# Keys, values and queries projected in transposed layout and placed as operand rows by DMA, in a two-layer attention and mixing kernel

**Profile.** The page is one execution under the profiler, slowest core; times in us unless marked ns, Lnnn a source line. Parts: engine busy times, 40 slices in busy tenths (PEclk is TensorE's granted clock), DMA queues, the critical chain, the costliest instruction groups (busy, mean ns, idle before and its releaser), DMA issues. The chain is left out here.

```text
span 927.0 us, 13699 instructions
## 1 busy us (share of the span) xinstructions
PE 786.1 (85%) x5179; PEld 342.5 (37%) x5179; DVE 709.3 (77%) x1299; ACT 566.8 (61%) x1062; POOL 165.8 (18%) x219
## 2 busy tenths in 40 slices
PE   3388999898999899999989999898858988966878
PEld 3332233322224222223422222222145656755666
DVE  2199878799887889988779999993046769858756
ACT  3712867888886888888698888888831221010132
POOL 2500023000001300001220000005123324543200
PEclk9755999999999999999999999999987989978889
DMA  8802000011100002010000000000000000000001
GB/s 307 262 2 80 13 1 1 2 43 42 72 1 2 1 1 85 7 66 2 2 1 2 2 2 1 1 2 2 1 1 0 1 1 0 1 1 0 1 0 46
DMA packets 18027, 24.50 MB, mean 26 GB/s; under 512 B 2972, under 2 KB 16424, under 8 KB 17960
## 3 DMA queue, kind: packets, MB, share of 16 engines
q1 hardware_dynamic: 17528, 23.40, 7.4%
q10 hardware_dynamic: 432, 0.20, 0.1%
HBM read 22.35 MB, written 1.05 MB: 25 GB/s over the span
## 5 line engine op out<-in xcount | busy, mean ns | idle before, releaser
L847 DVE TENSOR_REDUCE max_part<-p_ring 128x1 f32<-128x512 f32 x768 | 470.3, 682 | 38.0 <-PE p_ring L617 35.5
L759 ACT ACTIVATE probs<-p_sc 128x512 f32<-128x512 f32 (+1 forms) x832 | 434.3, 600 | 92.0 <-PE p_sc L649 91.9
L649 PE MATMUL p_sc<-q_t,k_t 64*128 64x512 bf16 (+1 forms) x832 | 255.2, 385 | 54.2 <-ACT probs L759 50.9
L617 PE MATMUL p_ring<-k_t,q_t 64*128 64x512 bf16 (+1 forms) x1024 | 265.4, 351 | 7.5 <-issue 4.4
L669 PE MATMUL p_pv<-probs,v_aug 128*32 128x512 f32 (+1 forms) x1664 | 223.3, 609 | 0.1
L649 PEld LDWEIGHTS p_sc<-q_t,k_t 64*128 64x128 bf16 (+1 forms) x832 | 64.8, 95 | 330.4 <-ACT probs L759 267.1
L617 PEld LDWEIGHTS p_ring<-k_t,q_t 64*128 64x128 bf16 x1024 | 69.4, 95 | 53.3 <-DVE max_part L847 36.5
L453 POOL TENSOR_TENSOR max_split<-neg_max,zeros 128x16 bf16<-128x16 f32 x16 | 3.6, 223 | 338.8 <-DVE neg_max L857 338.8
L1477 DVE TENSOR_TENSOR_SCAN states<-w_all,states,kv_in 128x256 f32<-128x256 f32 x64 | 48.6, 831 | 0.3
L669 PEld LDWEIGHTS p_pv<-probs,v_aug 128*32 128x32 f32 (+1 forms) x1664 | 32.8, 108 | 41.3 <-issue 31.3
L1119 PE MATMUL bank<-mixed,w_t 128*128 128x256 f32 x128 | 33.9, 412 | 9.1 <-issue 9.1
(11 more groups left out here) (172 smaller groups left out, 790.1 us busy)
## 6 DMA issues: line engine op xcount, KB each, us to landing
mask<-in_mask_Bx1xSxS_ff_dram SPq DMA_DIRECT2D x4, 1601.0 KB, 9.1
ctx_nat<-in_ctx_dram SPq DMA_DIRECT2D x4, 1536.0 KB
probs<-in_mask_Bx1xSxS_ff_dram SPq DMA_DIRECT2D x1, 1601.0 KB, 17.1
w_nat<-in_mask_Bx1xSxS_ff_dram SPq DMA_DIRECT2D x1, 1601.0 KB, 20.5
x_bat<-in_x_dram SPq DMA_DIRECT2D x4, 256.0 KB
x_nat<-in_x_dram SPq DMA_DIRECT2D x1, 1024.0 KB
out_dram<-o_nat SPq DMA_DIRECT2D x4, 256.0 KB, 2.1
q_t<-max_t SPq DMA_DIRECT2D x32, 6.0 KB
```

The costliest lines, as they stand in the source:

```text
L617: mm = pe.matmul(out[:, at:at + s1 - s0], q_t[rows, u, h, lt * P:(lt + 1) * P], k_t[rows, u, s0:s1], start=True, stop=not masked)
L649: mm = pe.matmul(out, k_t[rows, u, t * P:t * P + r], q_t[rows, u, heads, :], start=True, stop=not masked)
L759: act.activation(probs[0:r, t_buf(u, t), score_tile(j), :], p_sc[0:r, e % SCORE_BUFFERS, :], ACT.Exp).then_inc(exp_done, 1)
L847: ins = dve.tensor_reduce(max_part[:, lt, half, hh, k:k + 1], sc, AX.X, ALU.max)
```

**Timings so far.**

| what | value |
|---|---|
| time, median of 3 | 926.52 us (925.32 to 926.89) |
| the profiled execution | 928.78 us, its span 927.0 us |
| TensorE (PE) busy | 786.1 us, 85% |
| TensorE weight loads (PEld) | 342.5 us, 37% |
| VectorE (DVE) busy | 709.3 us, 77% |
| ScalarE (ACT) busy | 566.8 us, 61% |
| GpSimd (POOL) busy | 165.8 us, 18% |
| DMA | 24.50 MB in 18027 packets |

**Computes.**

```python
def attention_layer(hidden_state, encoder_hidden_state, encoder_attention_mask, Wq, bq, Wk, bk, Wv, bv, Wo, bo, gamma, beta):
    # H = 256, NH = 32, KVH = 8, HD = 8, GROUPS = 4; b = 4, l = 256, s = 1601
    q = hidden_state @ Wq + bq
    k = encoder_hidden_state @ Wk + bk
    v = encoder_hidden_state @ Wv + bv
    q = q.reshape(b, l, KVH, GROUPS, HD).transpose(0, 2, 3, 1, 4)
    k = k.reshape(b, s, KVH, HD).transpose(0, 2, 1, 3)
    v = v.reshape(b, s, KVH, HD).transpose(0, 2, 1, 3)
    scores = jnp.einsum('bkgld,bksd->bkgls', q, k) * scale
    scores = scores + encoder_attention_mask[:, :, None, :, :]
    attn = jax.nn.softmax(scores, axis=-1)
    out = jnp.einsum('bkgls,bksd->bkgld', attn, v)
    out = out.transpose(0, 3, 1, 2, 4).reshape(b, l, H)
    x = out @ Wo + bo + hidden_state
    return layer_norm(x) * gamma + beta
...
```

**Modification.** Weights take the stationary side of the projections, so that queries, keys and values come out with channels on the partitions. The columns of Wk are loaded in the order of the operands, those of Wq are permuted once on GpSimd; biases become columns and are added by ScalarE as it empties the projection. The split into three bf16 terms works on this layout in place (on VectorE for batch 0, on GpSimd for the others), and 24 transfers for each unit copy rows of the terms to their rows of q_t and k_t. Only the values are turned back by TensorE (13 transposes for each batch). q_aug, k_aug, the copies of repeated terms and their transposes are gone, and with them 10 of 25 users of p_ring for each batch; the matmuls contract over the used rows alone (48 or 51 of 64).

```diff
-CTX_ROUNDS, KV_ROUNDS = -(-ST // 2), -(-ST // 4)
-PREP = ([("ctxT", n, "act") for n in range(CTX_ROUNDS)] + [("xT", 0, "act"), ("q", 0, "dve")]
-        + [("kv", n, "dve") for n in range(KV_ROUNDS)])
-for _u in range(UNITS):
-    PREP += [("qT", _u, "act"), ("kT", 2 * _u, "act"), ("kT", 2 * _u + 1, "dve")]
-PREP_ACT = sum(r[2] == "act" for r in PREP)
-PREP_DVE = len(PREP) - PREP_ACT
-BEFORE_UNITS = len(PREP) - 3 * UNITS
-
-
-def emptied(n):
-
-    return sum(r[2] == "act" for r in PREP[:n]), sum(r[2] == "dve" for r in PREP[:n])
+CTX_ROUNDS, KV_ROUNDS, VT_ROUNDS = -(-ST // 2), -(-S // BANK), -(-ST // 8)
+PREP = [("xT", 0), ("ctxT", 0), ("ctxT", 1), ("q", 0), ("ctxT", 2), ("kv", 0), ("ctxT", 3), ("ctxT", 4), ("kv", 1),
+        ("ctxT", 5), ("ctxT", 6), ("kv", 2), ("kv", 3), ("vT", 0), ("vT", 1)]
+PREP_AT = {step: n for n, step in enumerate(PREP)}
+CTX_USED = PREP_AT["ctxT", CTX_ROUNDS - 1] + 1
+PLACED = 2 * 2 * TERMS * 16
...
 TURN, LEAD = 8, 14
 EXP_LAG, MAX_LAG = 1.5, 1.5
-PREP_START, PREP_EVERY = 12, 6
+PREP_START, PREP_EVERY = 12, 5
...
+        add(UNIT * (g + 1) + 2.1, "split_max", b, u, 0)
         add(UNIT * (g + 1) + TURN + 0.6, "turn", b, u, 0)
+        add(UNIT * max(g - 2, UNITS * b - 1) + LEAD + 1 if b else 20 * (u - 1) + 0.1, "place", b, u, 0)
+        add(UNIT * max(g - 2, UNITS * b - 1) + LEAD + 12 if b else 16 + u, "v_copy", b, u, 0)
...
-        for n in range(BEFORE_UNITS):
+        at = split_at = start + LEAD + PREP_START
+        for n, (what, i) in enumerate(PREP):
             add(beside_values(at), "prep", b + 1, 0, n)
+            if what in ("q", "kv"):
+                split_at = max(split_at, at + 4)
+                for k in range(5):
+                    add(split_at, "split", b + 1, 0, (what, 5 * i + k))
+                    split_at += 2
...
-                sp.dma_start(wkv[:, :, 0:KVH * HD], Wk.rearrange("(t p) n -> p t n", p=P)).then_inc(weights_in, 16)
+                for half in range(2):
+                    for j in range(CT):
+                        sp.dma_start(wkv[:, j, 32 * half:32 * (half + 1)].rearrange("p (u d) -> p u d", d=HD),
+                                     Wk[j * P:(j + 1) * P, :].rearrange("p (u half d) -> half p u d", half=2, d=HD)[half]).then_inc(weights_in, 16)
...
+                def place(b, u):
+
+                    g = UNITS * b + u
+                    sp.wait_ge(q_split, 5 * (b + 1))
+                    sp.wait_ge(k_split, 5 * KV_ROUNDS * (b + 1))
+                    if b:
+                        sp.wait_ge(sc_full, E_PER_UNIT * (g - UNITS + 1))
+                        sp.wait_ge(max_done, A_PER_UNIT * (g - UNITS + 1))
+                    j, low = divmod(u, UNITS // CT)
+                    for half in range(2):
+                        for term in range(TERMS):
+                            rows = slice(SPLIT * half + HD * term, SPLIT * half + HD * (term + 1))
+                            at = 32 * half + HD * u
+                            sp.dma_start(k_t[rows, u, 0:S], k_part[at:at + HD, K_PART[term], :]).then_inc(operands_in[u], 16)
+                            at = 32 * (2 * low + half)
+                            sp.dma_start(q_t[rows, u, :, :], q_part[at:at + 32, Q_PART[term], j, :]).then_inc(operands_in[u], 16)
+
                 load_context(0)
                 for b in range(B):
                     sp.dma_start(mask_stage[b], mask[b, 0, :, :].rearrange("(t p) s -> p t s", p=P)).then_inc(mask_staged[b], 16)
-                sp.wait_ge(prep_act, CTX_ROUNDS + 1)
+                sp.wait_ge(k_clear, 1)
+                place(0, 0)
...
+                pool.wait_ge(weights_in, 96)
+
+                pool.tensor_copy(wq_p[:].rearrange("p j (k d g) -> p (j k) d g", k=8, d=HD),
+                                 wq[:].rearrange("p j (k g d) -> p (j k) d g", k=8, d=HD)).then_inc(wq_ready, 1)
...
+                def split(batch, what, step):
+
+                    i, step = divmod(step, 5)
                     k = step // 2
-                    part = block_of(aug, parts.index(k))
+                    if what == "q":
+                        full, part, done, at = q_f[:], q_part[:, k], q_split, 5 * batch
+                    else:
+                        lo, hi = BANK * i, min(BANK * (i + 1), S)
+                        full, part, done, at = kv_t[0:SPLIT, lo:hi], k_part[:, k, lo:hi], k_split, 5 * (KV_ROUNDS * batch + i)
                     if step:
-                        pool.wait_ge(done, 5 * batch + step)
+                        pool.wait_ge(done, at + step)
                     else:
-                        pool.wait_ge(prep_dve, PREP_DVE * batch + (1 + KV_ROUNDS if which else 1))
+                        pool.wait_ge(prep_done, len(PREP) * batch + PREP_AT[what, i] + 1)
+                        for placed in operands_in:
+                            pool.wait_ge(placed, PLACED * batch)
                     if step % 2 == 0:
-                        pool.tensor_copy(part, left(k)).then_inc(done, 1)
+                        pool.tensor_copy(part, full).then_inc(done, 1)
                     else:
-                        pool.tensor_tensor(left(k + 1), left(k), part, ALU.subtract).then_inc(done, 1)
-
-                pool.wait_ge(operands_clear, 4)
-                for kind, batch, u, n in FIRST + STEADY:
-                    if kind == "turn":
+                        pool.tensor_tensor(full, full, part, ALU.subtract).then_inc(done, 1)
...
+                            pe.wait_ge(ctx_loaded, 48 * (batch + 1))
                             for lt in range(LT):
                                 for j in range(CT):
                                     mm = pe.transpose(out[:, j * L + lt * P:j * L + (lt + 1) * P],
                                                       x_bat[:, lt, j * P:(j + 1) * P], ident_f[:])
                         elif what == "q":
-                            pe.wait_ge(prep_act, PREP_ACT * batch + CTX_ROUNDS + 1)
-                            for lt in range(LT):
+                            after("xT", 0)
+                            for jo in range(CT):
                                 for j in range(CT):
-                                    mm = pe.matmul(out[:, lt * C:(lt + 1) * C], x_t[:, j, lt * P:(lt + 1) * P], wq[:, j, :],
+                                    mm = pe.matmul(out[:, jo * L:(jo + 1) * L], wq_p[:, j, jo * P:(jo + 1) * P], x_t[:, j, :],
                                                    start=(j == 0), stop=(j == CT - 1))
                         elif what == "kv":
-                            for t in range(4 * i, min(4 * i + 4, ST)):
-                                r = rows_of(t)
-                                for j in range(CT):
-                                    mm = pe.matmul(out[0:r, (t % 4) * P:(t % 4 + 1) * P], ctx_t[:, j, t * P:t * P + r],
-                                                   wkv[:, j, :], start=(j == 0), stop=(j == CT - 1))
-                        elif what == "qT":
-                            if i == 0:
-                                pe.wait_ge(q_split, 5 * (batch + 1))
-                                pe.wait_ge(q_copied, batch + 1)
-                            for hh in range(GROUPS):
-                                for lt in range(LT):
-                                    pair = q_aug[:, lt, UH * i + 2 * hh:UH * i + 2 * hh + 2, :].rearrange("p h c -> p (h c)")
-                                    at = hh * L + lt * P
-                                    mm = pe.transpose(out_b[:, at:at + P], pair, ident_b[:])
+                            after("ctxT", min(2 * i + 1, CTX_ROUNDS - 1))
+                            lo, hi = BANK * i, min(BANK * (i + 1), S)
+                            for j in range(CT):
+                                mm = pe.matmul(out[:, 0:hi - lo], wkv[:, j, :], ctx_t[:, j, lo:hi], start=(j == 0), stop=(j == CT - 1))
                         else:
-                            if i == 0:
-                                pe.wait_ge(k_split, 5 * (batch + 1))
-                                pe.wait_ge(k_copied, batch + 1)
-                            for t in range(8 * (i % 2), min(8 * (i % 2) + 8, ST)):
-                                r = rows_of(t) + rows_of(t) % 2
-                                at = (t % 8) * P
-                                mm = pe.transpose(out_b[:, at:at + r],
-                                                  k_aug[0:r, t, i - i % 2:i - i % 2 + 2, :].rearrange("p h c -> p (h c)"), ident_b[0:r, 0:r])
+                            after("kv", min(2 * i + 1, KV_ROUNDS - 1))
+                            for t in range(8 * i, min(8 * i + 8, ST)):
+                                r, at = rows_of(t), (t % 8) * SPLIT
+                                mm = pe.transpose(out[0:r, at:at + SPLIT], kv_t[SPLIT:P, t * P:t * P + r], ident_f[SPLIT:P, SPLIT:P])
...
-                def copy_terms(batch, which):
-
```

(106 more changed lines are left out.)

100 lines of the change are left out of this document (37 added, 63 removed).

**Outcome.** The kernel now needs 2.6% more time.

The changed kernel takes 951.81 us (median of 4, 950.61 to 971.44) against 926.44 us for the kernel before, a ratio of 1.0265 (95% interval 1.0246 to 1.0284): 25.4 us slower, where 901 us had been forecast.

What follows compares the result with a forecast made beforehand. Attention was taken to be paced by TensorE and VectorE together, TensorE carrying the excess of prepared batches. From 926.5 us, -24 for these batches, 0 at the start and -2 for batch 0 gave 900.5, likeliest 901 us, range 887 to 918.

Steps and rivals of the forecast that it cites:

- What the prepared batches save: Batches 1 to 3, prepared during attention: less TensorE work and fewer ring users give back 24 us over three batches.
- the 75 us by which batches with preparation are slower: Attention: 11 unit intervals at about 38.8 us against an estimated 32 us without preparation; TensorE said to carry the excess.
- 10 of 25 ring users: Prepared batches: ring users fall from 25 to 15, so starved maxima recover; in proportion the excess would shrink 30 us.
- 2 us for batch 0: Batch 0: it loses its turning of units 1 to 3 as well, forecast at -2 us.
- The sum for TensorE: Each prepared batch: turning keys (4.8 us) and queries (2.5) goes, projection saves 1.3, value transposes add 2; net -6.6, -20 for three.
- 8 long matmuls instead of 52: Key and value projection of each prepared batch: same columns in fewer matmuls, saving perhaps 1.3 us of TensorE.
- The value transposes: TensorE in each prepared batch: 13 transposes of values are new and add about 2 us.
- Nothing lost at the start: Path to the first chunk: k_aug copies go, 24 placing transfers come in, mask flag as late as before; 0 us.
- 24 issues of 0.25 us: Start, ahead of the first chunk: small placing transfers cost 0.25 us of issue each, 6 us and a landing.
- The way to slower: Two units placed before each batch: 48 issues at 1 us take 48 us, three stalls of 24 us, 973 us; slower 0.08.

**Why the prediction was wrong.**

The prediction was 901 us and faster; the kernel took 951.8 us, 25.4 us slower than before. The main cause is the issue of the transfers that place the operands of batch 0, 0.65 to 0.70 us each, 96 in all, on a queue that works in order. With such transfers alone, and the waits for them, added to the kernel before, it took 37.7 us longer (963.6 against 925.9 us). That the issue and not the data takes the time is shown by a kernel that issues the 24 placings of unit 0 from two queues: its first chunk waited about 8 us less.

- **What the prepared batches save: the right size, the cause in part argued.** TensorE was said to carry the 75 us by which batches with preparation are slower, and removing its work and 10 of 25 ring users to give back 24 us. With nearly all placings of batches 1 to 3 left out, the time from the first unit's maxima to the last's fell from 556.1 to 527.2 us, 28.9 us where 24 us were forecast (plus 2 us for batch 0). The sum for TensorE was 20 us of busy time and the rows give 18.9 us, but two of its terms are off and cancel. The projection saved 0.6 us for three batches and not 3.9 us: "8 long matmuls instead of 52" counts matmuls of the program on one side and records of the trace on the other, where each matmul of this projection has two (16 against 52). The value transposes cost 3.4 us and not 6 us. From 150 to 300 us TensorE is the busiest engine in the kernel before and in the one with nearly all placings left out (137 of 150 us in both, VectorE 130 and 134 us); what of the 28.9 us is its work, what the ring and what the other engines, no run separates.
- **Nothing lost at the start: the step that failed.** The start was put at 0 us and cost 42.3 us up to the issue of the first maxima. The first chunk was said to wait for 24 issues of 0.25 us, hidden behind the flag that tells whether the mask is added. The price was taken from transfers of a weight vector into two rows. The transfers that the change adds go from on-chip rows to 8 rows, and one much closer to them was in the trace before, the pair that places the maxima, 1.64 us for two:

```profile
84.33 1.64 SPq L406 DMA_DIRECT2D q_t<-max_t  x2
```

With 0.7 us, 24 take 17 us; and they start only behind the last key split, at 40.7 us. The first chunk moved from 47.0 to 59.2 us.

- **The order of the queue: left out.** The placings of units 1 to 3 of batch 0 were not looked at, since they are needed late. But 72 of them, 51 us, stand on the queue behind the loads of the second layer and ahead of the maxima of unit 0. Those were copied at 99.0 us and issued at 126.6 us, and TensorE, whose next instruction needed them, stood for 27.8 us. The first chunk of unit 1 waited 5.6 us for its own placings as well. In all, the first maxima were issued 42.3 us later than before.
- **A late start is not made up.** In the kernel before with the transfers alone, first to last maxima took 555.4 us against 556.1 us, so the late start passed whole to the end.
- **The way to slower: the right mechanism in the wrong place.** The prediction named 48 issues ahead of each batch at 1 us each, three stalls of 24 us and 973 us, with a chance of 0.08. At 0.7 us they take 34 us and hold a unit's maxima back by some 4 us, not 24; but TensorE's clock was 0.50 for almost 10 us behind such a hold. With the placings the changed kernel gives back 15.9 us between first and last maxima and not 28.9 us: 13 us lost (17.6 us, if the kernel with nearly all placings left out is compared with the one that differs from it in that alone).
- **The account.** 37.7 us for the transfers of batch 0, 3.5 us for splits that end later, 13.0 us for placings in prepared batches, less 28.9 us for the work saved, makes 25.3 us; measured are 25.4 us. That they agree so closely is no proof: 3.5 and 13.0 us are what was left over between the marks of two traces. The terms come from different kernels, whose order of placings in batch 0 differs, so each is good to a few us.

A repair shows up only in part. With the maxima of unit 0 ahead of two units' placings, the first maxima came 27 us and the last ones 19 us earlier, and the time stayed at 951.6 us, because TensorE's clock was then at 0.50 from about 655 to 700 us in the profiled execution (and all four took as long). An execution of the changed kernel with the clock as low there took 971.4 us, so the repair is worth some 20 us. Of the missing 8 us, 3.8 us are a wait of TensorE for GpSimd, whose splits for the next batch wait for all placings of batch 0 to land and stand ahead of its split of the next maxima. With the first unit also placed from two queues three of five executions took 921.6 to 924.4 us (ratio 0.9956, 0.9937 to 0.9974), the other two 940 us at a lower mean clock.

The Trainium skill, "DMA: Bandwidth & Descriptors", section "Issuing engines are not separate DMA queues", says that issuing from several engines only saves the time of starting the transfers, usually small beside the transfers themselves. The mechanism agrees with the trace, the size does not for this shape: a placing held the queue for 0.65 to 0.70 us, from the end of the last issue to the first chunk it took 1.4 us, and splitting 24 issues over two queues brought the first chunk 6.3 us forward.

**What to carry to other kernels.**

Price an added transfer by one of the same kind in the trace, and lay all transfers of its queue on a line of time, in the order of the program: a small urgent one waits for every bulky one ahead of it, whatever that one is needed for. Where a matmul or a copy is replaced by many small transfers, the queue that issues them is a new engine with a load of its own, here 17 us for each unit of 36 us. Look also at what waits for the last of these transfers to land before it may overwrite their source. And look at the granted clock of the last stretch before you judge a repair by its total.

**What the runs showed of the hardware.**

- The granted clock stayed at 0.50 (1.2 GHz) for 40 us and more while TensorE was busy for over 9 of every 10 us, and by their times and mean clocks it did so in some executions of a kernel and not in others. It costs 16 to 20 us here: the stretch from the last maxima to the end took 303.5 us against 284 to 287 us. None of 39 executions of the kernel before, alone or with the transfers added, took the longer time; of 41 executions of kernels in the new layout 13 did, among them all four of the one with the maxima of unit 0 ahead of two units' placings. The matmuls of the new layout contract over 48 or 51 rows where those before have 64; no run changes that alone, and what decides was not found.
- A stall of nearly 4 us of TensorE (211.0 to 214.8 us) was followed by almost 10 us at a granted clock of 0.50, although it was busy for 5.0 of 5 us. The Trainium skill, "TensorE: Matmul & The Clock Gate", section "HAM oscillation — how this bites in real kernels", describes waits for DMA after which the next matmuls begin cold. The trace agrees.
- Transfers of 25 KB into 8 rows and of 16 KB from 32 rows into 8 occupied the queue of SyncE about equally, 0.65 and 0.67 us in the median; on that of ScalarE the 12 of 16 KB took 0.68 to 0.79 us. Transfers of 1 KB into two rows took 0.25 us.
